# Graph network layers: gathered rows as the moving operand of the sums, and four products per counting round

### What does this kernel compute?

```python
h = jnp.maximum(_layernorm(x, axis=-1), 0.0)
h = h @ lin_w.T + lin_b
for i in range(3):
    m = h @ weight[i]
    agg = jax.ops.segment_sum(m[src], dst, num_segments=n_nodes)
    gi = agg @ w_ih.T + b_ih
    gh = h @ w_hh.T + b_hh
    # ir, iz, inn and hr, hz, hn are the thirds of gi and gh
    r = jax.nn.sigmoid(ir + hr)
    z = jax.nn.sigmoid(iz + hz)
    n = jnp.tanh(inn + r * hn)
    h = (1.0 - z) * n + z * h
out = x + h
```

### Which lines change?

The sum of a step swaps its operands: the one-hots become the weights (72 columns: the two quads' windows side by side) and the gathered rows with all three pieces (384 columns) are moved, eight products a step instead of 24. The result has nodes on partitions; VectorE adds the three pieces up, and one step later TensorE transposes the 72 rows, and VectorE adds the two windows to `aggT`. What waits for these adds moves by one step. In the counting rounds the four chunks' column ranges are chosen and ordered so that the first two cover the window without overlap, which takes four products of 12 to 19 columns per block instead of seven of 8 to 12.

```diff
-SUBLOW = (0, 4, 11, 18)
-SUBW = (12, 16, 17, 18)
+SUBLOW = (0, 0, 11, 19)
+SUBW = (12, 19, 17, 17)
+SUBORDER = (1, 3, 0, 2)
...
         if layer == 0:
-            return -(-quads // 2) - 1
+            return -(-quads // 2)
...
-        return max(steps, superblock_step(k))
+        return max(steps + 1, superblock_step(k))
...
     def added(layer, s):
-        return 2 * (STEP0[layer] + min(s, STEPS[layer]))
+        return 2 * (STEP0[layer] + min(max(s - 1, 0), STEPS[layer]))
...
-        def window(n, q):
-            return psum[:, 4 + n % 2, q * W:(q + 1) * W]
+        def node_sums(n):
+            return psum[0:2 * W, 4 + n % 2, 0:MW]
+
+        def both_windows(n):
+            return psum[:, 4 + n % 2, MW:MW + 2 * W]
+
+        def window(n, h):
+            return psum[:, 4 + n % 2, MW + h * W:MW + (h + 1) * W]
...
             def sum_chunk(n, i):
-                h, c = i // QC, i % QC
-                for k in range(PIECES):
-                    mm = nc.tensor.matmul(window(n, h), rows[:, n % RING, i, k * P:(k + 1) * P],
-                                          onehot[:, n % 3, i, :], start=(c == 0 and k == 0),
-                                          stop=(c == QC - 1 and k == PIECES - 1))
+                mm = nc.tensor.matmul(node_sums(n), onehot[:, n % 3, i, :], rows[:, n % RING, i, :], start=(i == 0),
+                                      stop=(i == 2 * QC - 1))
                 if i == 2 * QC - 1:
                     mm.then_inc(s_sum, 1)
+
+            def transpose_sums(n):
+                pe.wait_ge(s_red, n + 1)
+                nc.tensor.transpose(both_windows(n), sums[n % 2][0:2 * W, :], ident[0:2 * W, 0:2 * W]).then_inc(s_tr, 1)
...
-                covered = 0
-                for c in range(QC):
+                for k, c in enumerate(SUBORDER):
                     n = 2 * HB * SUBW[c]
-                    low, high = SUBLOW[c], SUBLOW[c] + SUBW[c]
                     x_round = xs[j % XSLOTS][c][:, n * i:n * (i + 1)].rearrange("p (b w) -> p b w", w=SUBW[c])
-                    if covered > low:
-                        nc.tensor.matmul(by_block[:, :, low:covered], blocks_oh[j % 2][:, c, :],
-                                         x_round[:, :, 0:covered - low], start=False, stop=True, skip_group_check=True)
-                    mm = nc.tensor.matmul(by_block[:, :, covered:high], blocks_oh[j % 2][:, c, :],
-                                          x_round[:, :, covered - low:], start=(c == 0), stop=True,
-                                          skip_group_check=(c > 0))
-                    covered = high
+                    mm = nc.tensor.matmul(by_block[:, :, SUBLOW[c]:SUBLOW[c] + SUBW[c]], blocks_oh[j % 2][:, c, :],
+                                          x_round, start=(k == 0), stop=True, skip_group_check=(k > 0))
...
                         rows_ready(n)
                         for i in range(2 * QC):
                             sum_chunk(n, i)
+                    if 1 <= s <= STEPS[layer]:
+                        transpose_sums(n - 1)
...
-                        made = nc.vector.tensor_scalar(onehot[:, n % 3, h * QC + c, :], iota_lo[:, 0:W],
+                        made = nc.vector.tensor_scalar(onehot[:, n % 3, h * QC + c, :],
+                                                       iota_pair[:, W - h * W:3 * W - h * W],
                                                        edge_rel[:, q * QC + c:q * QC + c + 1], None, ALU.is_equal)
...
+            def add_pieces(n):
+                dve.wait_ge(s_sum, n + 1)
+                if n >= 2:
+                    dve.wait_ge(s_tr, n - 1)
+                nc.vector.tensor_reduce(sums[n % 2][0:2 * W, :], node_sums(n).rearrange("p (k d) -> p d k", d=P), AX_X,
+                                        ALU.add).then_inc(s_red, 1)
...
-                dve.wait_ge(s_sum, n + 1)
+                dve.wait_ge(s_tr, n + 1)
...
                     if s < STEPS[layer]:
-                        add_step(layer, s, n)
+                        add_pieces(n)
+                    if 1 <= s <= STEPS[layer]:
+                        add_step(layer, s - 1, n - 1)
```

More of the change, by code:

```diff
@@ L120, in gated_graph_layers @@
     TILES_AT = [schedule(layer) for layer in range(LAYERS)]
-    TILES_LAST = [{STEPS[layer] + TILE_SPACING[layer] * t: t for t in range(NT)} for layer in range(LAYERS)]
+    TILES_LAST = [{STEPS[layer] + 1 + TILE_SPACING[layer] * t: t for t in range(NT)} for layer in range(LAYERS)]
     def all_steps(layer, tiles_at):
@@ L155, in gated_graph_layers @@
         ident = sb("ident", [P, P])
-        onehot = sb("onehot", [P, 3, 2 * QC, W], BF16)
+        onehot_r = sb("onehot_region", [P, 3 * 2 * QC * W])
         iota_hi = sb("iota_round", [P, RW], F16)
-        iota_lo = sb("iota_block", [P, P], BF16)
+        iota_pair = sb("iota_block", [P, W + P], BF16)
+        iota_lo = iota_pair[:, W:W + P]
         plan = sb("plan", [1, 2, NQ], I32)
@@ L183, in half_at @@
             return reg[:, byte // 4:byte // 4 + n // 2].bitcast(dt)
+        npre_at = 5
+        sums = [temps[:, npre_at * TN + b * P:npre_at * TN + (b + 1) * P] for b in range(2)]
         hbuf = [temps[:, b * TN:(b + 1) * TN] for b in range(2)]
-        gr, gz, gn, npre, blend, hnew, r1, xres = (temps[:, (2 + b) * TN:(3 + b) * TN] for b in range(8))
+        gr, gz, gn, blend, hnew, r1, xres = (temps[:, b * TN:(b + 1) * TN] for b in (2, 3, 4, 6, 7, 8, 9))
+        npre = gn
         mst = r1
@@ L193, in gated_graph_layers @@
         XIOTA = NB * max(SUBW)
+        first_two = [(SUBLOW[c], SUBLOW[c] + SUBW[c]) for c in SUBORDER[:2]]
+        assert first_two[0][0] == 0 and first_two[0][1] == first_two[1][0] and first_two[1][1] == W and XIOTA <= 2048
         XSLOTS = min(XSLOTS_MOST, (PB - 2 * EVB - 2 * XIOTA) // XB)
@@ L243, in gated_graph_layers @@
         xcount = half_at(temps, 8 * TN * 4, RW, F16)
[L245 to L248, removed]
+        PBLK = PRO * PTB
+        onehot = half_at(onehot_r, 0, 3 * 2 * QC * 2 * W, BF16).rearrange("p (b c w) -> p b c w", b=3, w=2 * W)
+        bn = onehot_r[:, 0:6 * PBLK].rearrange("p (b k) -> p b k", k=6)
+        meanvar = onehot_r[:, 6 * PBLK:8 * PBLK].rearrange("p (b k) -> p b k", k=2)
+        std = onehot_r[:, 8 * PBLK:9 * PBLK]
+        rstd = onehot_r[:, 9 * PBLK:10 * PBLK]
         s_w = sem("weights_loaded")
@@ L287, in gated_graph_layers @@
         s_sum = sem("step_summed")
+        s_red = sem("pieces_added_up")
+        s_tr = sem("step_sums_transposed")
         s_add = sem("gathered_sums_added")
@@ L490, in std_of @@
                 act.wait_ge(s_var, i + 1)
-                nc.scalar.activation(std[:], meanvar[:, :, 1], ACT.Sqrt, bias=eps).then_inc(s_std, 1)
+                nc.scalar.activation(std, meanvar[:, :, 1], ACT.Sqrt, bias=eps).then_inc(s_std, 1)
             std_of(0)
@@ L850, in _ @@
                 dve.wait_ge(s_std, i + 1)
-                nc.vector.reciprocal(rstd[:], std[:]).then_inc(s_rstd, 1)
+                nc.vector.reciprocal(rstd, std).then_inc(s_rstd, 1)
                 dve.wait_ge(s_rstd, i + 1)
@@ L878, in _ @@
             nc.vector.tensor_copy(iota_hi[:], iota_i).then_inc(s_iota, 1)
-            nc.vector.tensor_copy(iota_lo[:], iota_i[:, 0:P]).then_inc(s_iota, 1)
+            nc.vector.tensor_scalar(iota_pair[:], iota_i[:, 0:W + P], -float(W), None, ALU.add).then_inc(s_iota, 1)
             nc.vector.tensor_copy(group_f, group_i).then_inc(s_iota, 1)
@@ L990, in extra_windows @@
                             for c in range(QC):
-                                key_step(nc.vector.tensor_scalar(xlo[:, c, :], iota_lo[:], xlow[:, c:c + 1], None,
+                                key_step(nc.vector.tensor_scalar(xlo[:, c, :], iota_lo, xlow[:, c:c + 1], None,
                                                                  ALU.is_equal))
@@ L1046, in add_step @@
                         lows[first + k] = value
-                dve.wait_ge(s_sum, n + 1)
+                dve.wait_ge(s_tr, n + 1)
                 if s == 0 and layer:
                     dve.wait_ge(s_zero, NT * layer)
-                if layer:
-                    dve.wait_ge(s_dadd, max(dense_done(layer, s), 1)) if dense_done(layer, s) else None
+                if layer and dense_done(layer, s + 1):
+                    dve.wait_ge(s_dadd, dense_done(layer, s + 1))
                 for h, q in enumerate(quads_of(layer, s)):
@@ L1117, in block_onehot @@
                 for c in range(QC):
-                    made = nc.vector.tensor_scalar(blocks_oh[j % 2][:, c, :], iota_lo[:],
+                    made = nc.vector.tensor_scalar(blocks_oh[j % 2][:, c, :], iota_lo,
                                                    los[:, j * QC + c:j * QC + c + 1], None, ALU.is_equal)
```

### Where does the old version spend its time?

How to read it: one execution, slowest core, us unless ns; L and a number is a source line. 1 busy time by engine, 2 the same in 40 slices (tenths; PEclk the granted TensorE clock), 3 DMA queues, 4 the chain that set the end, 5 groups by cost and what they waited for, 6 DMA issues and landing times.

```text
span 4666.7 us, 84102 instructions
## 1 busy us (share of the span) xinstructions
PE 3542.0 (76%) x31796; PEld 2433.7 (52%) x31797; DVE 1801.4 (39%) x7602; ACT 1105.5 (24%) x2162; POOL 3435.9 (74%) x3518
## 2 busy tenths in 40 slices
PE   5256656666556566665289999999987999999998
PEld 4145545555445455554145565565654555555555
DVE  7445545544445454453222232232331232222223
ACT  4044444444344444443000110110110000000000
POOL 4777777777777777777577777777756777777775
PEclk8577777877777777776599999999988999999999
DMA  6556666665566666566567777787886777878776
GB/s 214 171 158 183 178 181 175 183 175 171 166 174 178 180 177 182 174 175 199 148 222 262 257 252 254 257 259 247 263 259 201 260 251 254 265 243 261 258 253 187
DMA packets 726236, 992.58 MB, mean 213 GB/s; under 512 B 74424, under 2 KB 606520, under 8 KB 725816
## 3 DMA queue, kind: packets, MB, share of 16 engines
q1 hardware_dynamic: 471336, 582.73, 38.3%
q0 software_dynamic: 165888, 339.96, 25.3%
q10 hardware_dynamic: 88592, 64.25, 4.4%
HBM read 755.57 MB, written 231.08 MB: 211 GB/s over the span
## 4 chain that ended last, share of the span: by engine, by line
PE 42%; POOL 38%; issue 13%; DMA 3%; DVE 2%; DVEq 1%; ACT 0%; POOLq 0%; ACTq 0%; SPq 0%
POOL ring_region L473 38%; PE psum L754 32%; PE psum L700 3%; PE psum L712 2%; DMA ring_region<-messages,edge_src 2%; DVE aggT L1070 1%; DVEq L1023 1%; PE psum L672 1%; PE psum L674 1%; PE psum L673 1%; PE psum L685 1%; PE psum L645 1%; DVE pieces_region L858 0%; PE psum L655 0%; DMA temps<-states 0%
## 5 line engine op out<-in xcount | busy, mean ns | idle before, releaser
L473 POOL DMA_INDIRECT ring_region<-messages,edge_src x3456 | 3375.4, 977 | 1137.5 <-issue 1036.0
L754 PE MATMUL psum<-stage_region,pieces_region 128*128 128x432 f16 x9408 | 1769.5, 347 | 0.0
L754 PEld LDWEIGHTS psum<-stage_region,pieces_region 128*128 128x128 bf16 x9408 | 913.8, 98 | 795.3 <-issue 22.8
L1056 DVE TENSOR_TENSOR aggT<-aggT,psum 128x36 f32 x864 | 166.6, 193 | 2188.2 <-PE psum L712 1938.5
L734 PE MATMUL psum<-pieces_region,stage_region 128*128 128x112 bf16 (+1 forms) x5376 | 864.0, 249 | 145.0 <-ACT pieces_region L593 132.2
L712 PE MATMUL psum<-onehot,ring_region 128*128 128x36 bf16 x10368 | 346.1, 184 | 811.7 <-DMA ring_region<-messages,edge_src 794.8
L593 ACT CAST pieces_region<-psum 128x504 f16<-128x504 f32 x1344 | 749.2, 579 | 501.5 <-PE psum L734 480.7
L712 PEld LDWEIGHTS psum<-onehot,ring_region 128*128 128x128 bf16 x10368 | 326.6, 100 | 883.2 <-issue 832.9
L734 PEld LDWEIGHTS psum<-pieces_region,stage_region 128*128 128x128 bf16 x5376 | 592.5, 111 | 278.3 <-issue 246.2
L732 PE MATMUL psum<-pieces_region,stage_region 128*128 128x112 bf16 (+2 forms) x4032 | 732.7, 253 | 0.0
L529 ACT ACTIVATE temps<-psum,small 128x256 f32<-128x256 f32 x147 | 69.6, 473 | 2113.1 <-PE psum L700 1947.5
(11 more groups left out here) (92 smaller groups left out, 1396.1 us busy)
## 6 DMA issues: line engine op xcount, KB each, us to landing
stage_region<-counts SPq DMA_DIRECT2D x448, 768.0 KB
counts<-pieces_region SPq DMA_DIRECT2D x192, 896.0 KB
ring_region<-messages,edge_src POOLq DMA_INDIRECT x3456
pieces_region<-messages SPq DMA_DIRECT2D x21, 1344.0 KB, 17.8
temps<-states ACTq DMA_DIRECT2D x147, 128.0 KB
messages<-pieces_out ACTq DMA_DIRECT2D x98, 192.0 KB
states<-temps ACTq DMA_DIRECT2D x98, 128.0 KB
messages<-ring_region SPq DMA_DIRECT2D x25, 384.0 KB, 3.2
```

The lines of the kernel that those rows point to most:

```text
L473: nc.gpsimd.indirect_dma_start(out=rows[:, n % RING, h * QC + c, :], out_offset=None, in_=messages[layer], in_offset=bass.IndirectOffsetOn ...
L754: mm = nc.tensor.matmul(psum[:, 6 + kg % 2, 0:DQ * W], res[:, b, piece * P:(piece + 1) * P], stage[v % ABUF][:, :, cols], start=(b == 0 an ...
L1056: nc.vector.tensor_tensor(cols, cols, window(n, h), ALU.add).then_inc(s_add, 1)
```

### What were the times without the change?

| what | before |
|---|---|
| time, median of 3 runs | 4671.79 us (4669.34 to 4672.22) |
| profiled execution: time / span | 4668.49 us / 4666.7 us |
| TensorE matmul busy (PE) | 3542.0 us, 76% |
| TensorE weight load busy (PEld) | 2433.7 us, 52% |
| VectorE busy (DVE) | 1801.4 us, 39% |
| ScalarE busy (ACT) | 1105.5 us, 24% |
| GpSimd busy (POOL) | 3435.9 us, 74% |
| PE busy, 1000 to 2000 us (first layer) | 614.37 us, granted clock 0.77 |
| PE busy, 2450 to 3000 us (second layer) | 535.37 us, granted clock 0.98 |
| PE busy, 4000 to 4500 us (third layer) | 485.90 us, granted clock 0.98 |
| sum products, L712 | x10368, 346.1 us busy |
| counting products, L734 and L732 | x5376 and x4032, 864.0 and 732.7 us busy |
| dense products, L754 | x9408, 1769.5 us busy |
| gathers, L473 | x3456, 3375.4 us busy |

### What was expected?

GpSimd's gathers bound the first layer (no change); both engines are full in layers two and three. 186 us growth, 32 us absorbed, 12 us later ends: +166 us, taken as 155 us; 4827 us, between 4765 and 4875 us.

### Faster or slower?

The kernel now needs 2.9% more time.

The kernel after the change takes 4808.74 us (median of 8 runs, 4795.85 to 4818.23) against 4670.56 us of the kernel before on the same chip: 1.0292 times as long, 95% interval 1.0279 to 1.0304, or 138.2 us more. The profiled execution took 4812.8 us, its span is 4811.0 us.

The account below looks back on a forecast made before the run.

Parts of the forecast that it names:

- one cause: Layers two and three: GpSimd and TensorE are both full, so longer sum products lengthen the steps; slower given 93%.
- Price per step: TensorE's sums in layers two and three: eight products 1.34 us plus transpose 0.12 us against 0.60 us, 0.86 us more.
- Growth of TensorE's work: Layers two and three: 0.86 us more in some 216 of 224 steps that carry dense products, 186 us.
- the absorbed part: Layers two and three: TensorE's idle time takes up perhaps 0.15 us a step, 32 us.
- Later ends: End of every layer: the pieces' reduction and transpose make it later, about 4 us each, 12 us.
- The first layer: GpSimd's gathers set the pace; fewer counting products and changed sums only move TensorE's idle time: no gain, no loss.
- The strongest other side: GpSimd paces layers two and three, hiding longer sums; first-layer gathers speed up, saving about 90 us: 4580 us; faster 4%.

### Why was the prediction right, and where its sum was not?

The forecast was 4827 us, slower, by one cause: in layers two and three TensorE has no room, and the sums take longer with the rows as the moving operand. The kernel took 4808.74 us, 138.2 us more than before. **The main cause is that one.** Counted from start to start, a step's sums and their transpose take 1.37 us of TensorE instead of 0.60 us, and layers two and three, from the second layer's first gather to the end, take 2458.0 us instead of 2339.9 us in the profiled executions. With the new form kept but only 128 of the 384 columns moved, sums and transpose took 0.52 us and these layers 2322.7 us, the whole 4663.94 us, no longer than before. With none of the change, but four 432-column products more in each step that has dense products, the kernel took 4803.19 us. The length of the products is needed for the loss, and load of that size alone is enough.

**Price per step: right in kind, a little high.** The forecast put one product of 384 columns at the rate of the dense ones, 167 ns, and the transpose at 0.12 us: 0.86 us more a step. Measured were 163 ns, 0.07 us and 0.77 us. The price follows the columns that are moved, 3072 a step instead of 864: from start to start a product took 25 ns with 36 columns, 56 ns with 128, 163 ns with 384, and 182 ns with the dense products' 432.

**Growth of TensorE's work: the term that was too large.** The forecast took 186 us of growth, 32 us of it absorbed by TensorE's idle time. With 0.77 us and the 224 steps of the two layers the growth is 172 us. TensorE's busy time in the two layers grew by 145.8 us, since other groups fell (the GRU's input products from 163.0 to 150.1 us, the dense ones from 1769.5 to 1760.9 us), and its idle time fell by 27.7 us, from 138.7 to 111.0 us; the layers grew by the difference, 118.1 us. So the absorbed part was nearly right, and the growth was put too high. Most of what is missing from the 172 us can be the clock, which the forecast left out. The granted clock of these layers was 0.97 before and 0.98 after: TensorE spent 145.1 us of them at the lower of its two levels (1.2 GHz) before, 88.3 us of it busy, and 96.0 us after, 49.4 us of it busy. All of these stretches, 21 before and 12 after, begin in or just behind a wait of TensorE, half of them or more at a wait for VectorE's adds to `aggT`; such waits came 24 times and lasted up to 4.5 us before, 16 times and up to 3.6 us after. Dense products began 360 ns apart at the lower level and 182 ns at the higher (2.4 GHz), so half of the 38.9 us less of busy time there, about 19 us, is an estimate of what came back. The run with four dense products more a step agrees: TensorE was busy for 83.7 us at the lower level there, nearly as before, and these layers grew by 138.5 us. No run held the clock fixed. Of the forecast's 155 us some 151 us stood for these two layers (the rest for the first layer's end), 33 us too much.

**Later ends: right in size, not shown in its reason.** About 4 us for each layer were expected from the later reduction and transpose. In the traces the end of the second layer grew by 4.4 us and that of the third by 7.8 us; the wait before the second layer's first gather grew by 2.7 us. With 128 columns moved and all of the new chain kept, the ends of the second and third layer were 1.8 and 5.5 us shorter than before, and with four dense products more and no chain 2.2 and 3.7 us longer. So in these layers the ends went with TensorE's work and not with the chain, as far as differences of a few us in single traces tell; only the first layer's wait stayed longer with the short products (by 4.2 us).

**The first layer: the step that failed.** "I give this layer no gain and no loss", because GpSimd's gathers pace it and the changed products only move TensorE's idle time. That much holds: GpSimd waited for TensorE's sums 4.0 us in a 1000 us window after the change. But the forecast took the length of a gather as fixed and left VectorE out, and in the traces the layer took 26.2 us more, where two executions of one and the same first layer differed by 6 us. What VectorE does reaches the pace through the gathers: two that coincided with VectorE's quad one-hots, which build the counting operands, ended only 0.13 and 0.12 us after them, at 2.80 and 2.58 us instead of 0.95 us. After the change 222 of the layer's 1664 gathers were longer than 1.0 us instead of 182, with 112.1 us above 0.95 us each instead of 94.0 us; 99.3 and 81.4 us of this fell on gathers beside quad one-hots. When nearly all of the quad one-hots' columns were left out, a gather took 952 ns in both kernels, their first layers differed by 2.8 us, and the whole kernels by 116.7 us. So about 21 us of the loss (138.2 - 116.7) come from more time in such collisions. The Trainium skill, in the page "SBUF — State Buffer", section "SBUF: two separate sides", says that VectorE in its two-port modes locks GpSimd out of a shared port, so that descriptors of a DMA issued from GpSimd's queue cannot be written until the operation ends. The end times of these two gathers agree, as do those of 64 of the 182 before and 57 of the 222 after, which came at most 0.13 us after the end of a quad one-hot. Which port or mode it was, no run here shows. Why the collisions took more time is argued only: VectorE's bursts of one-hots start when TensorE has finished with an older quad, and the sums move that moment. More hits are not needed for it: with the sums alone only 178 gathers were longer than 1.0 us, with 107.9 us above 0.95 us each. With the counting change alone the first layer grew by 4.6 us, with the sums alone by 21.2 us, and with the sums' products cut to 128 columns by 11.8 us, at equal work on VectorE.

**The strongest other side** was that GpSimd, not TensorE, paces layers two and three, and the longer sums hide behind it. Half of that was true. With the short products of 128 columns the third layer's gathers hardly wait for TensorE, and from the first one's start to the last one's end they take 1125.7 us; before it was 1126.4 us. So before the change GpSimd set the pace of that layer, with TensorE close behind it, which fits that not all of the growth came through. It did not hide the rest: after the change the gathers of the second layer took 1187.8 us in place of 1135.5 us and those of the third 1180.1 us. Nor did the first layer's gathers run faster beside a TensorE with fewer counting products; with the counting change alone (four products a block) the kernel took 1.001 times as long (1.0 to 1.0019). What keeps that layer's gathers 1.31 us apart is the quad one-hots and not TensorE: with most of their columns left out, the kernel before began one every 1.27 us. (The 90 us named for this side are 100 us by its own figures, 1664 times 0.06 us.)

That the sum came within 18 us is in part luck: two errors stood against each other, some 33 us too much in layers two and three and some 22 us too little in the first, by the two traces.

### What carries over to other kernels?

When operands are swapped, price both forms by the difference of start times in the trace, and price them on the engine that binds the stage: fewer and larger products were slower here, since the 24 small ones cost 25 ns each and the eight large ones 163 ns. Where two engines run level, look for the second one's own length before counting an engine's growth in full; a run in which the growth is taken out again but the rest of the change stays tells them apart. Where GpSimd's gathers set the pace, look at the durations of single gathers beside VectorE's timeline: work that is far from VectorE's limit can lengthen them.

### What did the runs show of the hardware that was not expected?

A product of 36 moving columns with new 128 x 128 bf16 weights took 25 ns from start to start (24 in 0.60 us) in the second layer, its weight load hidden, though one load is recorded at 96 ns on the mean. The Trainium skill, in "TensorE: Matmul & The Clock Gate", section "Weight-path perf modes — Fast Weight Load (FWL) and DoubleRow", says that a faster weight load is in use for bf16 weights of 128 columns. No run here turned it off, so none shows whether the rate rests on it. The weights of 72 columns are recorded at 113 ns each and hide too, even behind products of 128 columns (0.45 us for eight).

The quad one-hots cost the first layer of the kernel before some 70 us through the gathers: with nearly all of their columns left out, the first layer's gathers took 1597.7 us in all instead of 1668.4 us and the second layer's first gather came at 2257.3 us instead of 2326.8 us, although VectorE was busy for only 491 of 1000 us there.
